# Down projection of a Strassen-form expert layer: which units are visited twice, and when the third resident sums are made

**Profiler page.** How to read it: one execution, slowest core, us unless ns; L and a number is a source line. 1 busy time by engine, 2 the same in 40 slices (tenths; PEclk the granted TensorE clock), 3 DMA queues, 4 the chain that set the end, 5 groups by cost and what they waited for, 6 DMA issues and landing times.

```text
span 2248.2 us, 34821 instructions; the slowest of 8 cores (2235.7 to 2248.2 us)
## 1 busy us (share of the span) xinstructions
PE 2169.0 (96%) x11809; PEld 1056.7 (47%) x11809; DVE 1374.8 (61%) x1983; ACT 623.7 (28%) x1091; POOL 463.5 (21%) x437
## 2 busy tenths in 40 slices
PE   5999999999899999999999999999999999999999
PEld 2445666655444444444444444444444444444444
DVE  5775554445677486774967758586555644486344
ACT  3615677533422232222222222222221000000000
POOL 0000000000043344343433333334331000000000
PEclk9999999999999999999999999999999999999999
DMA  8702362434577988979899788975956865886764
GB/s 215 211 12 56 70 102 37 77 113 151 125 159 140 182 156 157 179 135 190 145 181 160 139 189 134 195 135 102 213 98 227 185 156 142 275 281 165 158 150 118
DMA packets 109278, 338.11 MB, mean 150 GB/s; under 512 B 9330, under 2 KB 55730, under 8 KB 87218
## 3 DMA queue, kind: packets, MB, share of 16 engines
q0 software_dynamic: 28448, 177.74, 45.9%
q1 hardware_dynamic: 71154, 131.39, 18.6%
q10 hardware_dynamic: 9504, 26.74, 3.8%
HBM read 440.67 MB, written 72.91 MB: 228 GB/s over the span
## 4 chain that ended last, share of the span: by engine, by line
PE 86%; DMA 5%; DVE 5%; issue 3%; ACT 1%; DVEq 0%; POOL 0%; SPq 0%; ACTq 0%; POOLq 0%
PE PS L1069 67%; PE PS L729 4%; PE PS L888 4%; PE PS L781 2%; PE PS L761 2%; DMA AR<-wgu 2%; DMA AR<-x_perm 2%; PE PS L716 1%; PE PS L704 1%; DMA AR<-wdnb_d 1%; PE PS L1063 1%; DMA AR<-Wv 1%; PE PS L901 1%; PE PS L929 0%; DVE AR L1223 0%
## 5 line engine op out<-in xcount | busy, mean ns | idle before, releaser
L1069 PE MATMUL PS<-AR 128*128 128x512 bf16 x7384 | 1607.3, 379 | 12.9 <-ACT AR L1972 4.0
L1069 PEld LDWEIGHTS PS<-AR 128*128 128x128 bf16 x7384 | 717.4, 98 | 888.0 <-issue 34.5
L1972 ACT COPY AR<-PS 128x512 f32<-128x512 f32 x352 | 206.3, 586 | 737.8 <-PE PS L1069 724.9
L646 POOL TENSOR_TENSOR AR<-AR 128x512 f32<-128x512 f32 x88 | 119.1, 1354 | 474.8 <-ACT AR L1972 474.8
L1848 ACT ACTIVATE AR<-PS,AR 128x512 bf16<-128x512 f32 (+5 forms) x306 | 163.1, 597 | 111.7 <-PE PS L761 111.3
L1621 DVE TENSOR_TENSOR AR<-AR 128x1024 bf16<-128x1024 bf16 x88 | 71.6, 814 | 182.9 <-DMA AR<-wgu 152.0
L633 POOL TENSOR_TENSOR AR<-AR 128x512 f32<-128x512 f32 x88 | 127.1, 1445 | 153.3 <-ACT AR L1976 153.2
L2023 ACT COPY AR<-PS 128x512 f32<-128x512 f32 x19 | 11.1, 586 | 517.1 <-PE PS L1069 434.5
L729 PE MATMUL PS<-AR 128*128 128x512 bf16 x512 | 131.0, 381 | 3.5 <-DVE AR L1295 3.3
L1595 DVE TENSOR_TENSOR AR<-PS,AR 128x1024 bf16<-128x1024 f32 x112 | 131.2, 1212 | 0.0
L640 POOL TENSOR_TENSOR AR<-AR 128x512 f32<-128x512 f32 x88 | 124.3, 1412 | 23.3 <-ACT AR L1996 21.4
(11 more groups left out here) (148 smaller groups left out, 1780.7 us busy)
## 6 DMA issues: line engine op xcount, KB each, us to landing
AR<-wgu POOLq DMA_DIRECT2D x88, 1024.0 KB, 11.6
AR<-wdn POOLq DMA_DIRECT2D x20, 1408.0 KB, 11.7
AR<-xln_d SPq DMA_DIRECT2D x52, 512.0 KB, 16.0
AR<-x_perm SPq DMA_DIRECT2D x24, 1024.0 KB, 9.9
act_d<-AR SPq DMA_DIRECT2D x88, 256.0 KB, 9.3
wdnb_d<-wdn POOLq DMA_DIRECT2D x12, 1408.0 KB, 20.0
AR<-wdnb_d POOLq DMA_DIRECT2D x12, 1408.0 KB, 8.7
AR<-act_d SPq DMA_DIRECT2D x8, 1408.0 KB, 15.7
```

Of the source, the lines that this page charges most:

```text
L646: gp.tensor_tensor(out=TD, in0=TD, in1=TC, op=ALU.add).then_inc(u1_done, 1)
L1069: ins = nc.tensor.matmul(bank, left(k), right(k), start=(first and k == 0), stop=(k == steps - 1), skip_group_check=True)
L1972: se.copy(out=out, in_=bank).then_inc(done, 1)
```

**Timings so far.**

| what | value |
|---|---|
| time, median of 3 runs | 2253.14 us (2252.3 to 2253.77) |
| profiled execution: time, span of its slowest core | 2249.78 us, 2248.2 us |
| spans of the eight cores, 0 to 7 | 2235.7, 2248.2, 2246.5, 2235.8, 2247.5, 2236.1, 2248.1, 2241.9 us |
| PE (TensorE, matmul) busy | 2169.0 us, 96% of the span |
| DVE (VectorE) busy | 1374.8 us, 61% |
| ACT (ScalarE) busy | 623.7 us, 28% |
| POOL (GpSimd) busy | 463.5 us, 21% |
| chain that ended last | PE 86%, DMA 5%, DVE 5%, issue 3%, ACT 1% |
| mean DMA rate | 150 GB/s |

**Computes.**

```python
x = x + attention(layernorm(x))            # 4 x 2048 x 2048, 16 heads, 4 key heads
h = layernorm(x)                           # N = 8192 tokens, 1024 to a core
xg = h[:, None, :] + einsum('ngi,ghi->ngh', soft, mask_up_w)      # 8 groups
g = einsum('ngh,gih->ngi', xg, gate_proj_w)                       # 2048 -> 1408
u = einsum('ngh,gih->ngi', xg, up_proj_w)
a = silu(g) * u
d = einsum('ngi,ghi->ngh', a, down_proj_w)                        # 1408 -> 2048
x = x + einsum('ng,ngh->nh', scalar, d)
```

**Patch.** The list of visits changes, and with it the order of the units in the 32 steps, the number of visits (19 before, 22 after) and the steps at which the resident operands of piece 1 are first used. Written as unit and pieces, the visits of before are 0a, 1ab, 0b, 2ab to 5ab, 6a, 7ab, 6b, 8a, 9ab, 8b, 10ab to 15ab. Those of after are 0a, 1a, 2ab, 1b, 0b, 3ab, 4ab, 5a, 6a, 7ab, 6b, 5b, 8a, 9a, 10ab, 9b, 8b, 11ab to 15ab. Piece 1 is first used at step 3 instead of 2 in the first round, and at step 19 instead of 18 in the second; piece 0 at steps 0 and 16 in both. Four of the eight resident sums of the third build (second round, piece 0) are issued on VectorE at the beginning of its work for step 15, the other four stay at the end of it.

```diff
-    VISITS = ([(0, (0,)), (1, (0, 1)), (0, (1,))] + [(u, (0, 1)) for u in range(2, 6)] +
-              [(6, (0,)), (7, (0, 1)), (6, (1,)), (8, (0,)), (9, (0, 1)), (8, (1,))] +
-              [(u, (0, 1)) for u in range(10, 16)])
+    VISITS = ([(0, (0,)), (1, (0,)), (2, (0, 1)), (1, (1,)), (0, (1,)), (3, (0, 1)), (4, (0, 1))] +
+              [(5, (0,)), (6, (0,)), (7, (0, 1)), (6, (1,)), (5, (1,))] +
+              [(8, (0,)), (9, (0,)), (10, (0, 1)), (9, (1,)), (8, (1,))] +
+              [(u, (0, 1)) for u in range(11, 16)])
...
         for q, (v, p) in enumerate(STEPS):
             single = len(VISITS[v][1]) == 1
+            if q == OPENS[1, 0] - 1:
+                for m in range(4):
+                    resident_sum(2, m)
             if 1 <= q and q + 1 < 32 and (single or q != ENDS[v]):
                 down_sums(q + 1)
...
             for r in range(2):
                 for pp in range(2):
                     if (r or pp) and q == OPENS[r, pp] - 1:
-                        for m in range(8):
+                        for m in range(4 if (r, pp) == (1, 0) else 0, 8):
                             resident_sum(2 * r + pp, m)
```

**After the run.** New time over old: 1.0103, so slower.

The changed kernel takes 2276.94 us (median of 4 runs, 2274.79 to 2278.24) against 2253.45 us: the ratio is 1.0103, 95% interval 1.0085 to 1.0120, so 23 us or 1.0% are lost.

The account below looks back on a forecast made before the run. TensorE was taken to run the down part almost without gaps, so only waits could move the end: 8 to 14 us of new waits less 3 us, about plus 7 on 2253.1, gave 2260 us, range 2253 to 2267.

Parts of the forecast that it names:

- The place that looks too tight is the beginning: Opening of step 2: banks not yet drained of unit 1, so TensorE waits 8 to 14 us more.
- Around the change of rounds five short visits in a row, with their stores and loads, may add a microsecond or two.: Change of rounds: stores and loads of five successive short visits may add a microsecond or two.
- With four of the eight done a step sooner these waits should go: minus 3 us: First step of second round: M5, M6, M7 and M4 no longer wait 3.1 us for third resident sums.
- Nothing after it gives TensorE time back: After the new waits at the beginning, TensorE cannot recover the 8 to 14 us lost.

Follow-up runs that it names:

- the half sums alone: Kernel before with only four of the eight third resident sums issued a step sooner, visits unchanged; ratio 1.0012 (1.0001 to 1.0023), 2.7 us more.

**Why the prediction was wrong.**

The sign was right (slower), the time was not: 2260 us were forecast, at most 2267, and 2277 us measured.

In the down projection ScalarE copies the first product of a visit, M1, out of its bank, and VectorE adds the others to blocks that are loaded and stored again. The next visit can open only behind that copy and those adds. The main cause of the loss is that the new order of visits wants this done one step (16.7 us) sooner at two places where the stores of blocks run beside four loads of 1408 KB each that bring piece 1's rows. There the stores land late, the next blocks are loaded late, and TensorE waits. With the four loads at the change of rounds taken out of the changed kernel the ratio to the kernel before fell from 1.0103 to 1.0038, 14.6 us; no wait was left at steps 16 to 18, and a 256 KB store landed in 6.4 us instead of 20.9. With the beginning of the list changed alone the kernel lost 10.6 us (ratio 1.0047); with the four loads there taken away as well the waits at step 2 were gone on all eight cores and the ratio was 0.9970. The two losses make 25 us, the measured one is 23 us.

- **"The place that looks too tight is the beginning", 8 to 14 us of new waits.** Right in mechanism, roughly in size. The changed kernel shows the late copy of M1, then the late add at M5, the fourth product. The two waits together are 7.4 us on its slowest core, 1.1 to 11.4 us on the eight, and the beginning alone cost 10.6 us. Reading, in the trace before, when the second visit's blocks arrived, and asking when they would be wanted, was enough. The prediction did not say what makes the stores late: it is the four large loads.
- **"Around the change of rounds five short visits in a row, with their stores and loads, may add a microsecond or two."** This is the step that failed. The large loads there cost 14.6 us by the run without them, and step 18 opens 8.8 to 16.3 us late on the eight cores, 13.1 us on the slowest. The prediction counted only short visits (there are four in a row, steps 14 to 17, not five) and did not carry its own reading of the beginning over to this place. Part of it could be read: in the kernel before the copy of M1 of the visit ending at step 18 stood in ScalarE's queue behind block loads held up by stores beside the four large loads, and came at 2015.62, harmless because the next visit opened at step 19. The change makes a visit end at step 17 and the next open at step 18, which began at 2012.1: some 3.5 us of wait, and with the visits behind the change of rounds alone it was 0.8 to 4.6 us and 5.0 us of time. The rest of the wait comes with the half sums (with all eight sums put back it was 1.5 to 6.7 us): they let the stores of step 16 go out 4.8 to 6.1 us behind the first large load, where it is 9.8 to 12.8 us with the same visits and all sums at the end, and those nearer stores land in 16.5 to 23.0 us in place of 10.2 to 15.8 us.
- **"With four of the eight done a step sooner these waits should go: minus 3 us".** The waits went (none is left for these sums on the slowest core), the gain did not come. With the half sums alone the kernel got slower, ratio 1.0012 (1.0001 to 1.0023): the third product of step 18 then waits up to 6.9 us for the rows of piece 1. That the 3.1 us wait had been time in which those loads could land is argued from these traces, not isolated.
- **"Nothing after it gives TensorE time back".** Held, and it is a little worse: TensorE's clock falls in a long wait. In the changed kernel, on core 5 (us, busy time of the engines, clock, DMA share, GB/s):

```profile
2025.00:2030.00 5.00, 0.00 (x0) 0.00 (x0) 1.31 (x2) 0.00 (x0) 0.00 (x0) 0.64 1.01 423
2030.00:2035.00 5.00, 0.05 (x1) 0.08 (x2) 0.00 (x0) 0.59 (x1) 0.00 (x0) 0.50 0.69 272
...
2035.00:2037.00 2.00, 2.00 (x5) 0.65 (x6) 1.80 (x3) 0.00 (x0) 0.00 (x0) 0.50 0.68 162
2037.00:2039.00 2.00, 2.00 (x6) 0.73 (x5) 1.90 (x4) 0.00 (x0) 0.00 (x0) 0.50 0.56 214
...
2042.00:2050.00 8.00, 8.00 (x39) 3.64 (x38) 7.79 (x9) 0.00 (x0) 0.00 (x0) 1.00 0.54 166
```

  TensorE is idle from 2021.8 to 2034.95. The granted clock falls meanwhile and is 0.50, the 1.2 GHz level, when it starts again: 11 matmuls start in 4 us. At the 0.217 us of the full clock they would take 2.4 us, so 1.6 us are lost in this stretch alone. The Trainium skill, "TensorE: Matmul & The Clock Gate", section "Part 1: The HAM clock gate", names 1.2 and 2.4 GHz as the two states, and the rows agree. The prediction had no term for it.

The parts changed singly give 10.6 - 0.2 + 5.0 + 2.7 = 18 us of the 23 us. The 5 us between them would belong to the parts together, but the sum of four intervals is about as wide. A copy of M1 placed ahead of the block loads changed nothing (1.0099), so the order in ScalarE's queue is not the cause. With the new visits kept and all eight sums back at the end, the waits at step 18 fell to 1.5 to 6.7 us, but the time (1.0097, 1.0070 to 1.0124) did not fall measurably: what the half sums cost in time beside the new visits is open.

**What to carry to other kernels.**

Before a stretch of work is split so that its results are due one step sooner, find in the trace when the transfers that free its buffers really land at that place, and compare with the new due time; a late landing that ends no wait today is the first thing to look at. Do this at every place that the change touches, above all where large loads are issued: here such a split cost 10.6 us at the beginning and 5.0 us at the change of rounds, where the stores run beside large loads, and nothing (ratio 0.9999) where the stores of one-step visits came 36 us behind such loads. A short wait of the leading engine can be the time in which a later need is met; taking it away may only move it.

**What the runs showed of the hardware.**

A 256 KB store took 6.4 us to land, in the median, with the four loads of 1408 KB left out (three loads of weights of the same size were still issued in those 34 us), and 20.9 us (23.8 at most) where the four had been issued 5 us earlier on another engine's queue. The landing time went with the distance: with the first store 9.2 to 13.2 us behind the first of the four loads the stores took 9.7 to 15.8 us (medians of each core, in the kernel before, in the one with the visits behind the change of rounds alone, and in the changed kernel with all sums back at the end), with 4.8 to 7.5 us it was 14.9 to 23.0 us (in the changed kernel and the one with the half sums alone).

So stores issued sooner behind such loads did not land sooner: on core 1 with the half sums alone the blocks of step 16 were stored from 1992.51 on and the last of the next block loads went out at 2020.3, 27.8 us later; on core 1 of the kernel before it was 1997.69 and 2015.1, 17.4 us.

A block load of 256 KB took 3.0 us just ahead of a load of 1408 KB of weights and 13.0 us just behind it (1744.45, 1745.49 and 1745.7 on core 5 of the changed kernel).
